# A modulated FFT and FFN layer on eight cores: the modulation staged in eight buffers of W1's home, its products on four partition groups

**Trace summary.** The page is one execution under the profiler, slowest core; times in us unless marked ns, Lnnn a source line. Parts: engine busy times, 40 slices in busy tenths (PEclk is TensorE's granted clock), DMA queues, the critical chain, the costliest instruction groups (busy, mean ns, idle before and its releaser), DMA issues.

```text
span 1317.3 us, 22882 instructions; the slowest of 8 cores (1309.0 to 1317.3 us)
## 1 busy us (share of the span) xinstructions
PE 1264.7 (96%) x7789; PEld 757.6 (58%) x7789; DVE 912.8 (69%) x2028; ACT 350.6 (27%) x523; POOL 50.8 (4%) x98
## 2 busy tenths in 40 slices
PE   7989778899999999999999999999999999999998
PEld 1212544475756666665657575666666665657574
DVE  3434667587787868777777777786868787777431
ACT  1111251422223232323232322323232323232320
POOL 1010200000000000000000000000000000000000
PEclk9987898999999999999999999999999999999999
DMA  8899999847565656566576756555665666563634
GB/s 283 277 244 215 203 193 215 202 153 219 173 188 179 188 177 186 188 183 185 175 226 195 222 167 202 196 181 174 186 200 166 201 189 190 175 210 124 201 126 158
DMA packets 116548, 254.03 MB, mean 193 GB/s; under 512 B 29155, under 2 KB 61047, under 8 KB 111954
## 3 DMA queue, kind: packets, MB, share of 16 engines
q1 hardware_dynamic: 102128, 198.83, 49.3%
q0 software_dynamic: 13248, 53.16, 16.8%
q10 hardware_dynamic: 1058, 0.58, 0.2%
HBM read 229.12 MB, written 43.33 MB: 207 GB/s over the span
## 4 chain that ended last, share of the span: by engine, by line
PE 72%; DVE 11%; DMA 10%; DVEq 4%; issue 2%; ACT 1%; SPq 0%; POOL 0%; ACTq 0%; POOLq 0%
PE ps L719 28%; PE ps L739 23%; PE ps L599 6%; DMA w2r<-W2T 4%; PE ps L693 3%; PE ps L696 3%; PE ps L769 3%; PE ps L664 2%; DMA xt_scr<-xnb 2%; DMA w2bf_scr<-w2r 2%; DMA xs<-wmod 1%; PE ps L634 1%; DMA h1t<-xt_scr 1%; PE ps L660 1%; DVE st L861 1%
## 5 line engine op out<-in xcount | busy, mean ns | idle before, releaser
L739 PE MATMUL ps<-w2r,hid 128*128 128x512 bf16 x2016 | 452.1, 381 | 11.1 <-DMA w2r<-W2T 11.0
L719 PE MATMUL ps<-h2t,w1t 128*128 128x256 bf16 x4096 | 459.9, 273 | 1.3 <-ACT h2t L1327 1.3
L719 PEld LDWEIGHTS ps<-h2t,w1t 128*128 128x128 bf16 x4096 | 401.4, 98 | 56.3 <-issue 2.3
L739 PEld LDWEIGHTS ps<-w2r,hid 128*128 128x128 bf16 x2016 | 197.5, 98 | 245.7 <-issue 18.1
L1460 ACT ACTIVATE hid<-ps 128x512 bf16<-128x512 f32 x256 | 152.9, 597 | 409.5 <-PE ps L719 409.5
L909 DVE TENSOR_SCALAR h1t<-h1t,sacol 128x256 bf16<-128x256 bf16 x128 | 34.3, 342 | 46.7 <-DMA h1t<-xt_scr 30.5
L693 PE MATMUL ps<-wgc,h2t 128*128 128x512 bf16 x256 | 61.8, 385 | 3.0 <-ACT h2t L1327 2.0
L696 PE MATMUL ps<-ut,h2t 128*128 128x512 bf16 x256 | 60.9, 381 | 0.0
L940 DVE TENSOR_TENSOR tmp<-ps,bsb 128x256 f32<-128x256 f32 x32 | 13.6, 424 | 61.3 <-ACT bsb L1436 58.6
L599 PE MATMUL ps<-w2r,sil 128*4 128x512 f32 x96 | 46.6, 640 | 8.9 <-DMA w2r<-wmod 8.9
L1442 ACT ACTIVATE hls<-ps 128x512 f32<-128x512 f32 x32 | 19.1, 597 | 133.9 <-PE ps L696 130.2
(11 more groups left out here) (257 smaller groups left out, 1167.9 us busy)
## 6 DMA issues: line engine op xcount, KB each, us to landing
w2r<-w2bf_scr SPq DMA_DIRECT2D x240, 512.0 KB, 5.0
xs<-x POOLq DMA_DIRECT2D x32, 512.0 KB, 5.6
out<-xs POOLq DMA_DIRECT2D x30, 512.0 KB, 3.3
w2r<-wmod SPq DMA_DIRECT2D x12, 1024.0 KB, 9.0
xs<-wmod SPq DMA_DIRECT2D x12, 1024.0 KB, 11.2
w1t<-W1T POOLq DMA_DIRECT2D x8, 1024.0 KB, 44.8
w2r<-W2T POOLq DMA_DIRECT2D x16, 512.0 KB, 16.0
w2bf_scr<-w2r SPq DMA_DIRECT2D x16, 512.0 KB, 9.1
```

The costliest lines, as they stand in the source:

```text
L719: mm = pe.matmul(psap[:, 2 + p % 2, T * j:T * (j + 1)], w1t[:, grp, c, o:o + 128], h2t[:, t % 2, c, :], start=(c == 0), stop=(c == 7))
L739: mm = pe.matmul(bout[g][h], hid[:, w % 2, 2 * i + j, 128 * g:128 * (g + 1)], w2r[:, k % 4, j, 512 * h:512 * (h + 1)], start=(w == 0 and i ...
```

**Timings so far.**

| what | value |
|---|---|
| median of 3 runs | 1343.21 us |
| lowest, highest | 1317.81, 1542.92 us |
| profiled execution: time, span | 1318.82, 1317.3 us |
| cores, spans | 1309.0 to 1317.3 us |
| PE, weight loads, DVE, ACT, POOL busy | 96%, 58%, 69%, 27%, 4% of the span |
| chain that ended last | PE 72%, DVE 11%, DMA 10%, DVE's sequencer 4% |
| on that chain, W2's first read, its store as bf16 | 4%, 2% |

**Computes.**

```python
mod = (silu(c) @ wmod).reshape(16, 6, 1, E)          # c 16 x 1024, wmod 1024 x 6144
sa, ca, ga, sb, cb, gb = (mod[:, i] for i in range(6))
ga, gb = (sign(g) * max(abs(g), 0.25) for g in (ga, gb))
h = layernorm(x) * (1 + ca) + sa
D = fractal_dimension(h)                              # of the first sequence's first row
x1 = ifft(fft(h) * wave_filter(D, E)).real
bits = (sigmoid(x1 @ W_el + b_el) > 0.5)
x = x + ga * (x1 + golay_correct(bits) @ W_le + b_le)
h = layernorm(x) * (1 + cb) + sb
r = clip(layernorm(h) @ router_W.T + router_b, -10, 10)
Z = top8_gate(softplus(r))
dyn = ((h @ unit_rows(U).T) * Z) @ unit_rows(V) * gamma
x = x + gb * (gelu(h @ W1.T) @ W2.T + dyn)
```

**Patch.** The modulation is staged in eight buffers of 1 MB in W1's home, and none in W2's ring or in the slots of x. x of tile 0 is read at once, x of tile 1 after ten units; each W1 load waits for the unit that had its place; four W2 loads stand between the fourth and the fifth W1 load. Each product of 512 columns is split into two of 256, and the four quarters of a piece go to PSUM partitions 0, 32, 64 and 96 of one bank; ScalarE copies four quarters into the row. Tile 0's first norm and its transposes come ahead, and the tables come behind unit 17.

```diff
@@ -151,9 +151,8 @@
     d0 = A("d0", [1, 40], F32)
     dcol = A("dcol", [32, 4], F32)
 
-    xsf = xs.ap().rearrange("p a b -> p (a b)")
-    w2f = w2r.ap().bitcast(F32).rearrange("p a b c -> p (a b c)")
-    wm_st = [w2f[:, 0:2048], w2f[:, 2048:4096], xsf[:, 2048:4096], xsf[:, 4096:6144]]
+    w1f = w1t.ap().bitcast(F32).rearrange("p a b c -> p a (b c)")
+    wm_st = [w1f[:, (r + 2) % 8, :] for r in range(8)]
     rowf = [b.ap().bitcast(F32).rearrange("p a b -> p (a b)") for b in (wgc, ut, vg)]
     modr = [rowf[p // 2][0:4, E * (p % 2):E * (p % 2 + 1)] for p in range(6)]
     gambc = h2k.ap().bitcast(F32).rearrange("p a b -> p (a b)")
@@ -192,7 +191,7 @@
         return (2 * t + g) % 6
 
     names = (
-        "cst_d c_d ht_d wle_d wel_d x00_d silu wm_d0 wm_d1 wm_d2 wm_d3 wm_used "
+        "cst_d c_d ht_d wle_d wel_d x00_d silu wm_d0 wm_d1 wm_d2 wm_d3 wm_d4 wm_d5 wm_d6 wm_d7 wm_used "
         "lnb_d rb_d row_c gate_ga gate_gb rows_d rows_e "
         "sacol_mm sacol_c cst_c cnt_v cnt_ln dvec_c dbc_mm arg_c sin_a frfi_c "
         "a_mm bb_c w_mm ext_c ext_d cabst_d nnst_d nn_mm nn_c cc_mm cc_a cc_v wels_c mw_mm mwt_c mwf_mm mwel_c "
@@ -272,9 +271,9 @@
         sp.wait_ge(S["last_d"], 64)
 
     def wmod_load(sp, i):
-        if i >= 4:
-            sp.wait_ge(S["wm_used"], i - 3)
-        sp.dma_start(out=wm_st[i % 4], in_=wmodh[i]).then_inc(S[f"wm_d{i % 4}"], 16)
+        if i >= 8:
+            sp.wait_ge(S["wm_used"], i - 7)
+        sp.dma_start(out=wm_st[i % 8], in_=wmodh[i]).then_inc(S[f"wm_d{i % 8}"], 16)
 
     def row_store(sp, kind, piece, ready, count, done):
         sp.wait_ge(S[ready], count)
@@ -342,19 +341,20 @@
     def gpsimd_program(pool):
         pool.dma_start(out=welf, in_=welh.rearrange("p c j -> p (c j)")).then_inc(S["wel_d"], 16)
         pool.dma_start(out=wlef, in_=wleh[:]).then_inc(S["wle_d"], 16)
-        pool.wait_ge(S["wm_used"], 4)
         x_load(pool, 0)
         pool.wait_ge(S["cst_c"], 1)
         pool.dma_start(out=ht_sb[0:24, 32:44], in_=hth[:]).then_inc(S["ht_d"], 16)
         pool.dma_start(out=lnbc[:], in_=lnbh[:]).then_inc(S["lnb_d"], 16)
+        pool.wait_ge(S["wm_used"], 10)
+        x_load(pool, 1)
         pool.wait_ge(S["cabst_d"], 16)
         pool.wait_ge(S["nnst_d"], 16)
-        for q in range(8):
+        for q in range(4):
             w1_load(pool, q)
-        pool.wait_ge(S["wm_used"], 24)
-        x_load(pool, 1)
         for l in range(4):
             w2_cast_load(pool, l)
+        for q in range(4, 8):
+            w1_load(pool, q)
         pool.wait_ge(S["sacol_mm"], 1)
         pool.wait_ge(S["dvec_c"], 1)
         pool.dma_start(out=wgc.ap().rearrange("p c j -> p (c j)"), in_=rwh[:]).then_inc(S["rw_d"], 16)
@@ -390,11 +390,10 @@
             pool.dma_start(out=oh[b, t0:t0 + 128, :], in_=xs[:, s, :]).then_inc(S[f"x_out{s}"], 16)
 
     def w1_load(pool, q):
+        pool.wait_ge(S["wm_used"], 17 + q)
         pool.dma_start(out=w1t[:, (q + 2) % 8, :, :].rearrange("p c j -> p (c j)"), in_=w1h[q]).then_inc(S[f"w1_d{q}"], 16)
 
     def w2_cast_load(pool, l):
-        if l == 0:
-            pool.wait_ge(S["wm_used"], 24)
         if l >= 4:
             pool.wait_ge(S["w2_free"], l - 3)
             pool.wait_ge(S[f"w2s{l % 4}"], 16 * (l // 4))
@@ -508,19 +507,23 @@
 
     def pe_setup(pe):
         pe.wait_ge(S["silu"], 1)
-        for i in range(8):
+        for i in range(7):
             pe_unit(pe, i)
         pe.wait_ge(S["cst_d"], 112)
+        pe_h1(pe, 0)
+        pe_unit(pe, 7)
+        pe.wait_ge(S["h1_c"], 1)
         pe.wait_ge(S["row_c"], 1)
         pe.wait_ge(S["row_c"], 2)
         for k in range(16):
             mm = pe.transpose(psap[:, 0, 4 * k:4 * (k + 1)], modr[k // 8][:, 128 * (k % 8):128 * (k % 8 + 1)], i4[:, 0:4])
         mm.then_inc(S["sacol_mm"], 1)
-        for i in range(8, 11):
+        for i in range(8, 12):
             pe_unit(pe, i)
+        pe.wait_ge(S["h1_c"], 2)
         pe.wait_ge(S["dvec_c"], 1)
         pe.matmul(psap[0:32, 1, 0:4], onef[0:1, 0:32], d0[0:1, 36:40], start=True, stop=True).then_inc(S["dbc_mm"], 1)
-        pe_unit(pe, 11)
+        pe_unit(pe, 12)
         pe.wait_ge(S["frfi_c"], 1)
         pe.matmul(psap[0:32, 2, 0:64], dft[:, 0:32], tabs[:, 0:64], start=True, stop=False)
         pe.matmul(psap[0:32, 2, 0:64], dft[:, 32:64], tabs[:, 64:128], start=False, stop=True).then_inc(S["a_mm"], 1)
@@ -533,27 +536,25 @@
         pe.matmul(psap[0:32, 3, 64:96], tabs[:, 416:448], dft[:, 96:128], start=False, stop=True)
         pe.matmul(psap[0:32, 3, 96:128], tabs[:, 448:480], dft[:, 64:96], start=True, stop=False)
         pe.matmul(psap[0:32, 3, 96:128], tabs[:, 480:512], dft[:, 96:128], start=False, stop=True).then_inc(S["w_mm"], 1)
-        pe_unit(pe, 12)
-        pe_unit(pe, 13)
+        for i in range(13, 18):
+            pe_unit(pe, i)
         pe.wait_ge(S["sacol_c"], 1)
-        pe_h1(pe, 0)
-        for i in range(14, 20):
-            pe_unit(pe, i)
         pe_tables(pe)
         pe.wait_ge(S["gate_ga"], 1)
         pe_bcast(pe, 2, 2)
         pe_lat(pe, 0)
+        pe_unit(pe, 18)
         pe.wait_ge(S["row_c"], 4)
         pe.wait_ge(S["bc_c"], 2)
         pe_bcast(pe, 3, 2)
         pe_syn(pe, 0)
+        pe_unit(pe, 19)
+        pe_ws(pe, 0)
+        pe_conv(pe, 0, 0)
         pe.wait_ge(S["row_c"], 5)
         pe_bcast(pe, 4, 4)
-        pe_ws(pe, 0)
-        pe_conv(pe, 0, 0)
-        pe_unit(pe, 20)
         pe_conv(pe, 0, 1)
-        for i in range(21, 24):
+        for i in range(20, 24):
             pe_unit(pe, i)
         pe_h2(pe, 0)
 
@@ -593,11 +594,11 @@
         piece, u = i // 4, i % 4
         if u == 0 and piece >= 2:
             pe.wait_ge(S["row_c"], piece - 1)
-        pe.wait_ge(S[f"wm_d{i % 4}"], 16 * (i // 4 + 1))
+        pe.wait_ge(S[f"wm_d{i % 8}"], 16 * (i // 8 + 1))
         for j in range(2):
-            for h in range(2):
-                mm = pe.matmul(psap[0:4, 4 + 2 * (piece % 2) + h, :], sil[:, 2 * u + j, :],
-                               wm_st[i % 4][:, E * j + 512 * h:E * j + 512 * (h + 1)],
+            for q in range(4):
+                mm = pe.matmul(psap[32 * q:32 * q + 4, 4 + 2 * (piece % 2), 0:256], sil[:, 2 * u + j, :],
+                               wm_st[i % 8][:, E * j + 256 * q:E * j + 256 * (q + 1)],
                                start=(u == 0 and j == 0), stop=(u == 3 and j == 1))
         mm.then_inc(S["wm_used"], 1)
 
@@ -1082,6 +1083,7 @@
         v.drain()
         v.memset(ones12[0:12, 64:76], 1.0)
         v.drain().then_inc(S["cst_c"], 1)
+        v_norm1(v, 0)
         v_x00(v)
         v_wel(v)
         v_wle(v)
@@ -1089,7 +1091,6 @@
         v.wait_ge(S["sacol_mm"], 1)
         v.tensor_copy(sacol.ap().rearrange("p a b -> p (a b)"), psap[:, 0, 0:64]).then_inc(S["sacol_c"], 1)
         v_filter(v)
-        v_norm1(v, 0)
         v_uv(v, 0)
         v_gate(v, 2, "gate_ga")
         v_tables(v)
@@ -1343,9 +1344,9 @@
 
     def a_row(act, piece, plus_one):
         act.wait_ge(S["wm_used"], 4 * (piece + 1))
-        for h in range(2):
-            src = psap[0:4, 4 + 2 * (piece % 2) + h, :]
-            dst = modr[piece][:, 512 * h:512 * (h + 1)]
+        for q in range(4):
+            src = psap[32 * q:32 * q + 4, 4 + 2 * (piece % 2), 0:256]
+            dst = modr[piece][:, 256 * q:256 * (q + 1)]
             if plus_one:
                 op = act.activation(dst, src, AF.Identity, bias=cst[0:4, 2:3])
             else:
@@ -1374,6 +1375,7 @@
         table(act, 6)
         act.wait_ge(S["cst_c"], 1)
         a_row(act, 0, False)
+        a_h1(act, 0)
         a_row(act, 1, True)
         act.wait_ge(S["cnt_v"], 1)
         act.activation(d0[0:1, 21:26], d0[0:1, 16:21], AF.Ln).then_inc(S["cnt_ln"], 1)
@@ -1387,21 +1389,20 @@
         act.dma_start(out=AP(ext_h, 0, [[32, 32], [E, 3], [1, 32]]),
                       in_=extb.rearrange("p (a b) -> p a b", a=3)).then_inc(S["ext_d"], 16)
         table(act, 10)
-        a_h1(act, 0)
         act.wait_ge(S["ext_d"], 16)
         act.dma_start(out=cabst.rearrange("p (a b) -> p a b", a=2),
                       in_=AP(ext_h, 1, [[1, 128], [E, 2], [1, 384]])).then_inc(S["cabst_d"], 16)
         act.dma_start(out=nnst, in_=AP(ext_h, 2 * E + 1, [[1, 128], [1, 896]])).then_inc(S["nnst_d"], 16)
         a_row(act, 3, True)
-        a_row(act, 4, False)
         act.wait_ge(S["nn_mm"], 1)
         act.activation(nn[:, 512:896], bD[:, 0:384], AF.Copy).then_inc(S["nn_c"], 1)
         act.wait_ge(S["cc_mm"], 1)
         act.activation(cab[:, 1, :], bB[:, 0:384], AF.Copy).then_inc(S["cc_a"], 1)
         a_bcast(act, 1, 2, 0)
         a_bcast(act, 2, 2, 2)
+        a_row(act, 4, False)
+        a_qcopy(act, 0, 0)
         a_bcast(act, 3, 4, 3)
-        a_qcopy(act, 0, 0)
         a_qcopy(act, 0, 1)
         a_row(act, 5, False)
         a_h2(act, 0)
```

**Outcome.** The edit hardly moved the run time (-0.31%).

| | before | changed |
|---|---|---|
| median (20 runs each) | 1319.2 us | 1314.78 us |
| lowest | 1315.9 us | 1311.41 us |
| ratio, 95% interval | | 0.9969 [0.996, 0.9979] |
| profiled execution, slowest core's span | 1317.3 us | 1314.4 us |
| PE busy, mean granted clock of that core | 96%, 0.983 | 92%, 0.958 |

The ratio leaves out the runs in which one die of the chip was in its slower state, and the medians keep them. By the ratio the change is faster by 4.1 us of 1319.2 (the two medians differ by 4.4), where 10 us were forecast. From tile 1 to the end nothing moved: 1055.2 us from tile 1's first W1 product to the end before, 1055.1 us after. So all of the gain lies in the setup.

What follows compares the result with a forecast made beforehand. The prediction took the kernel as bound by transfers, not TensorE, until about 255 us. Taking 10 us of idle DMA time from the wait for W2's second batch, the rest unchanged, gave 1318 - 10 = 1308 us, range 1287 to 1323.

Steps and rivals of the forecast that it cites:

- Direction and place: Setup until about 255 us: bound by transfers; tile 1's start hangs on W2's second batch; gain only from idle DMA time.
- the units run at the pace of the loads: Modulation products on PE: 3.5 us a unit beside 3.1 us for 1 MB at 333 GB/s, taken as load-paced.
- if they don't [run together], little is lost: Quarter products on PE: a unit may cost a quarter if the four column groups run together; otherwise little is lost.
- I take 10 us from that wait, nearly all of which reaches the end: Wait for W2's second batch, landed at 207.98 us: about 10 us idle DMA before 185 us gives 1318 to 1308.
- The filter and conv of tile 0 move up by some 30 us: Tile 0 in setup: filter and convolution some 30 us earlier, with modulation read by about 80 us, products ending near 90.
- The risk named: W1 loads wait for units 16 to 23, DMA idles some 40 us, tile 0 at lower clock: about 1348 us; over 2% slower 0.08.

**Why the prediction was wrong: PE, not the loads, paced the units, and a second chain ended close behind.**

**Direction and place were right.** It said that the setup is bound by transfers, that the start of tile 1 hangs on W2's second batch of loads (those that fill its four buffers again), and that the change can gain only the DMA time that stood idle. The kernel became faster by 4.1 us of 1319.2 (0.9969, interval 0.996 to 0.9979), all before tile 1. Leaving 1.75 MB of bf16 weights out of the queue ahead of that batch moved the product it releases by 11.2 us.

**What brought the gain: "the units run at the pace of the loads", and "if they don't [run together], little is lost", failed.** The prediction laid the gain on the staging and took the quarters (products of 256 columns on four partition groups, in place of 512 on one) as a side matter. It is the other way round, and this is the main cause of the outcome: the shorter products bring the gain. The new staging and order with the old products of 512 columns took as long as the kernel before (0.9998, interval 0.9988 to 1.0008), and the quarters in the old staging gave 0.9959 (0.9945 to 0.9974), no less than the whole change. The trace of before had shown it: 3.5 us a unit (1 MB of the modulation matrix) on PE beside 3.1 us for its load means that PE is the slower one. In quarters a unit takes 0.98 us at the full clock and 1.9 us at the lower one, under the load's 3.1 us at both; only then is the load the pace. This step decides which part of the change gains, not how much the whole gains, as the change had the quarters in it; that is the next step. The Trainium skill, "TensorE: Matmul & The Clock Gate", section "Why this matters for your kernels", says that products of few output rows, put at different PSUM partition slices of 32, run at the same time in separate column groups, with 2.38x measured for three; the trace agrees, with 3.5x for four (3.47 to 0.98 us).

**How much: "I take 10 us from that wait, nearly all of which reaches the end" failed, mis-sized in both halves.** Of the idle DMA time before 160 us some 6 us were filled, not 10: the DMA share of the three windows of 20 us that were not full, 0.84, 0.85 and 0.83, became 0.86, 1.01 and 0.94, which is 5.8 us (over all eight windows the shares sum to 7.59 before and 7.91 after, 6.4 us). W2's second batch landed 6.6 us earlier on the slowest core (201.34 against 207.98). Of that, tile 1's first product got 2.8 us there, and some 3 us on the mean of all cores. A second chain ended close behind: router weights, U's norms, the scaling of V on DVE, then tile 1's second half. Before, that chain had a slack of 4.7 us on the slowest core and 2.4 us on the mean; after, it has none on any core, and it had moved by 0.4 and 0.9 us. The router's weights landed only 2.1 us earlier, as nearly the same bytes stand ahead of them, so PE, 10.3 us ahead by then, waited 5.98 us for them. On the slowest core 5.0 us passed DVE; PE then ran the next products at a granted clock of 0.50 to 0.66 after a wait of 3.4 us, and lost 2.7 us in them.

**Neither chain alone is the cause of that loss.** With the router's weights loaded ahead of two W1 loads, PE's wait for them was gone and tile 1's first convolution came 9.8 us earlier on the slowest core, but PE then waited 12.54 us for W2's batch: 0.9964, the changed kernel's time. DVE, which in the changed kernel waited for the second convolution on no core, then waited for it on all eight (2.0 to 4.7 us). With PE kept busy over the router's wait the first convolution of the slowest core came 2.3 us earlier, and the time stayed too (0.9969). Both chains hang on the same queue of loads, and each covers the other.

**"The filter and conv of tile 0 move up by some 30 us": it was 11 us** (first convolution at 100.4 against 111.5 us). The table of the filter could be made little sooner (stored from 58.1 us, from 60.6 before), and its way through DRAM, 8.2 us out and 18.1 back where 3.4 and 5.7 were measured before, now ran beside the modulation's loads, of which up to eight are in flight. The table was back at 84.8 us, later than before (about 75 us), and PE waited for it; before, PE took it up only at 96.2 us, behind its units. The modulation's loads filled their queue until about 90 us (the last, issued at 65.9 us, landed at 101.5), where 80 was forecast, and the products ended at 115 and not 90, since the last four stand behind tile 0's convolutions.

**The risk named came by half.** W1 waited unit by unit, as feared (10.0, 2.6 and 11.4 us in Pool's queue), but the DMA engines had other loads in hand meanwhile (1.02 from 80 to 106 us). With the products of 512 they had not: 0.84 and 0.88 there. The lower clock in tile 0 did come (0.57 from 80 to 106 us).

What stays open: whether staging, order and early norm cost anything once the quarters are in. The quarters alone have tile 1 ready 2.2 us before the whole change on the mean of the cores, but the intervals of the two times overlap. Of these 2.2 us, 1.3 can be put down to the products at the lower clock behind the wait for DVE (2.6 us on four of the eight cores of the changed kernel, none with the quarters alone), but no run kept the clock up there to show it.

**What to carry to other kernels.**

Where loads feed products, compare the time of one load with that of one product at the clock that is granted: the longer one is the pace, even at 3.1 against 3.5 us. Here, more buffers and a new order of loads moved nothing while the engine was the longer (0.9998). In a setup bound by transfers, count a gain as idle DMA time filled, and look for the chain that comes next: how long the next engine waits just behind the wait that goes (here DVE, 4.7 us on the slowest core and 2.4 us on the mean) is, with what that engine's own chain moves, all that the change can pass on. Moving one load ahead of another shifted the wait here from one product to the next; what moved the second convolution was fewer bytes ahead of it (11.2 us), or DMA engines that stood idle less (4.2 us with the quarters alone).

**What the runs showed of the hardware.**

- Four column groups, four output rows each, fp32: 16 records of 256 columns took 0.98 us, 8 of 512 in one group 3.47 us, for the same sums, both at a granted clock of 1.00.
- A transfer of some 0.2 MB through ScalarE's queue landed 18.1 us after its issue beside up to eight modulation loads of 1 MB from SyncE's, 5.7 us in the kernel before, with up to four. The Trainium skill, "DMA: Bandwidth & Descriptors", section "Issuing engines are not separate DMA queues", says that all issuing engines' transfers end on the same 16 engines and interleave; the trace agrees, with 8.2 us instead of 3.4 for one of 6 KB.
- Shorter products left PE idle, and the granted clock fell with it: 0.56 from 40 to 80 us (PE busy 20.66 of 40 us), 0.96 before (37.61 of 40). That cost the units little: ahead of seven of the ten in that stretch PE waited 0.7 to 2.1 us for the load all the same. It did cost where PE's products were last in the chain: the 15 products behind a wait of 3.44 us for DVE took 6.1 us at 0.50 to 0.66, 3.5 us at 1.00 in the kernel before.
